# A new order of the rounds in the first stage of a gated cross-attention kernel, and both score products of batch 0 ahead of their exponentials

## The chip, the cores and the metric

The kernel runs on one core of a Trainium2 chip. The metric is the device time of one execution in microseconds, as the median of several runs. A core has five engines with queues of their own, which run in order and wait for each other at semaphores: TensorE (PE, matmuls into the accumulator memory PSUM, eight banks of 512 float32 words a partition), VectorE (DVE), ScalarE (ACT), GpSimd (POOL) and SyncE (SP, which issues transfers here).

## The reference

Two gated blocks on x (8 batches, 256 tokens, 128 wide), with a context of 1601 tokens a batch:

```python
x = x + tanh(g_xattn[0]) * L0_xattn(layernorm(x), ctx)      # proj = x@W + b; softmax(proj @ ctx^T) @ ctx, one head
x = x + tanh(g_ffn[0]) * L0_ffn(layernorm(x), packed, ...)  # x to 8 bits by its row's maximum, times ternary weights
x = x + tanh(g_xattn[1]) * L1_xattn(layernorm(x), ctx, ctx, mask, ...)  # 16 heads of 8, masked keys left out
x = x + tanh(g_ffn[1]) * L1_ffn(layernorm(x), ...)          # top-2 of 8 experts, gelu(x@w0) * (x@w1) @ wo
```

The first two lines, and the queries, keys and values of the third, are the first stage of the kernel, which the change is about.

## The kernel before

The first stage handles one batch a round, in `round_(b, p)` of each engine; p is the parity of b, which picks one of two buffers. Rounds 0 to 2 and the last are written out in Python, 3 to 6 are a hardware loop. The order of the calls in `round_` is the order in the engine's queue; nothing reorders it. A round works on three batches at once:

- Batch b, its softmax: `scores(b, q, p)` is the product of the projected tokens of half q with the 1601 context columns (float32, four matmuls into PSUM banks 0 to 3, `S_ps`); VectorE takes the row maximum (`maximum`, L981), ScalarE the exponential (`softmax`, L758) and TensorE transposes the result in 13 tiles through banks 4 and 5 (`transposes`, L1530), which ScalarE copies out (`drain_probs`, three copies) and VectorE (`drain_rest`, the fourth). `keys` and `values` of the later head attention follow in the same two banks. The second score product overwrites the first, so it waits for the first one's exponential (`exp_done`).
- Batch b-1, its output: `product` multiplies the 13 transposed tiles with the context tiles (L1545, bank 6, `O_ps`), `back_O` turns the result back, `residual1` adds it to x, and `moments` and `quantise` (L1017 to L1029) make the 8-bit tokens xq.
- Batch b-2, its ternary layer: `quantised_T` transposes xq (L1561), `drain_xq` copies it, `linear` multiplies by the ternary weights (L1567) and adds to x; then a LayerNorm (`moments_c`, GpSimd's `rstd_c`, `normalise_c`), `tokens_c` and, a round on, `queries`.

For the next batch `tokens_T(b+1)`, `drain_xnT`, `project` and ScalarE's `drain_proj` make the projected tokens; all four go through a half of bank 7 (`M_ps`), which `linear` uses too. GpSimd splits keys and queries into three bfloat16 parts (`split_keys`, `split_queries`), which SyncE stores.

TensorE's calls in a round of the loop stood in this order, here without their conditions:

```python
scores(b, 0, p); queries(b - 3); transposes(b - 1, 1, b, 0)
quantised_T(b - 2)                       # waits for xq_ready
product(b - 1, 1 - p, 0, KT // 2); linear(b - 2); product(b - 1, 1 - p, KT // 2, KT)
tokens_T(b + 1); scores(b, 1, p); project(b + 1); back_O(b - 1)
transposes(b, 0, b, 1); tokens_c(b - 2); keys(b, p); values(b, p)
```

The mask is tested on the way: VectorE folds it in rounds 1 and 2 (`check`), TensorE counts its last 400 columns in round 2 (`count_masks`, 16 matmuls into bank 6), VectorE copies and judges the counts (`count_masks`, `check_counts`), and the flag decides which head attention follows. SyncE stores a row made of the counts (`mask_rows`).

After round 7 a ramp finishes the products of batches 6 and 7 and mixes in the first 42 score units of the head attention: a unit is one matmul of 400 keys (L1671) and its row maximum on VectorE (L1194), in a ring of PSUM banks, in which TensorE may be a few units ahead. The head attention, the output projection and the experts follow.

The functions that the change touches, with the lines of the profile:

## Time and profile before

| what | before |
|---|---|
| median of 3 runs (lowest, highest) | 692.02 us (687.92, 694.41) |
| the profiled execution, and its span | 693.53 us, 691.8 us |
| mean granted clock of TensorE, as a share of 2.4 GHz | 0.908 |
| busy: TensorE, VectorE, ScalarE, GpSimd | 572.4, 417.9, 261.7, 126.3 us |
| S(b,1), the second score product of batches 3 and 7, starts | 107.13, 203.07 us |

The span runs from the first to the last instruction; what the execution takes beyond it lies around it. The rounds end near 211 us of the span, the ramp near 261. Rows of a timeline show the start, the duration (of several instructions in a row: together), the engine, the line of the kernel, the operation with its output and inputs, and in brackets how long the engine had been idle and who released it.

### The profile page before, as it was taken

Reading aid. Unit: us, or ns where it says so; the run is one execution under the profiler, and the core shown is the slowest. Engines: PE = TensorE matmul, PEld = TensorE weight load, DVE = VectorE, ACT = ScalarE, POOL = GpSimd, SP = SyncE. Lnnn points to the kernel's source line nnn. Section 1 sums busy time; section 2 is a strip of 40 time slices with the busy share of each in tenths; the row PEclk is TensorE's granted clock in tenths of the full one; section 3 lists DMA queues with packets and bytes.
Section 4 is the critical chain, followed back from the end, with each engine's and each line's share of the span. In section 5 each row is a group of like instructions: output and inputs, shape, how many; then the busy total and the mean of one; then the engine's idle time right before and its main releaser. Section 6 shows DMA issues by size and latency. Waiting matters only on the chain.

```text
span 691.8 us, 9371 instructions
## 1 busy us (share of the span) xinstructions
PE 572.4 (83%) x2922; PEld 292.2 (42%) x2950; DVE 417.9 (60%) x949; ACT 261.7 (38%) x389; POOL 126.3 (18%) x180
## 2 busy tenths in 40 slices
PE   3687879778987579999999999966346899999988
PEld 1364646555665223333333333235223444444456
DVE  1678577677566887787787786025689322222223
ACT  1332223233323006666666766842013422222211
POOL 1245063254234320000000000014203000000021
PEclk9998889999998758999999999995559999999999
DMA  7082124325611001121121120300000011122002
GB/s 286 6 317 83 51 83 128 101 83 165 180 59 59 23 26 32 32 62 31 33 62 30 31 61 1 130 1 1 0 1 0 0 64 65 64 67 104 20 0 62
DMA packets 31011, 45.03 MB, mean 65 GB/s; under 512 B 3064, under 2 KB 27264, under 8 KB 29824
## 3 DMA queue, kind: packets, MB, share of 16 engines
q1 hardware_dynamic: 30256, 40.76, 18.4%
q10 hardware_dynamic: 720, 3.83, 1.5%
q8 instruction: 19, 0.31, 0.2%
q14 instruction: 16, 0.13, 0.1%
HBM read 35.26 MB, written 9.12 MB: 64 GB/s over the span
## 4 chain that ended last, share of the span: by engine, by line
PE 38%; issue 25%; DVE 22%; DMA 6%; ACT 4%; SPq 3%; POOL 2%; DVEq 0%; POOLq 0%; ACTq 0%
PE PS L1545 8%; PE PS L1793 6%; PE PS L1778 5%; PE PS L1671 5%; PE PS L1510 3%; DVE low L1194 3%; DMA high<-mask_rows 3%; PE PS L1999 2%; ACT high L852 2%; DMA high<-in_mask_head_dram 2%; DVE high L1017 2%; DVE qscale L1023 2%; ACT low L750 1%; PE PS L1803 1%; DVE high L1026 1%
## 5 line engine op out<-in xcount | busy, mean ns | idle before, releaser
L1194 DVE TENSOR_REDUCE low<-PS 128x1 f32<-128x400 f32 x256 | 139.8, 569 | 31.4 <-PE PS L1671 28.6
L852 ACT ACTIVATE high<-PS 100x1024 f32<-100x1024 f32 x128 | 124.9, 1024 | 36.7 <-PE PS L1778 36.7
L1671 PE MATMUL PS<-high 125*128 125x400 bf16 x256 | 89.4, 358 | 11.4 <-DVE low L1194 6.5
L1793 PE MATMUL PS<-high 100*32 100x256 f32 x1024 | 81.0, 390 | 0.9 <-ACT low L842 0.6
L1454 DVE TENSOR_TENSOR high<-PS,high 128x512 f32<-128x512 f32 x40 | 27.7, 692 | 77.2 <-PE PS L1958 77.2
L1778 PE MATMUL PS<-high 128*128 128x512 bf16 x228 | 71.5, 385 | 3.3 <-ACT high L852 1.2
L1545 PE MATMUL PS<-low 128*128 128x256 f32 (+1 forms) x208 | 62.0, 464 | 4.9 <-DVE cnt L1105 4.9
L1671 PEld LDWEIGHTS PS<-high 125*128 125x128 bf16 x256 | 25.3, 99 | 74.7 <-DVE low L1194 35.8
L1545 PEld LDWEIGHTS PS<-low 128*128 128x128 f32 (+1 forms) x208 | 48.1, 238 | 13.5 <-issue 5.0
L1510 PE MATMUL PS<-low 128*128 128x512 f32 (+1 forms) x128 | 52.5, 556 | 1.4 <-ACT low L758 0.8
L915 ACT ACTIVATE high<-PS 128x512 f32<-128x512 f32 x40 | 23.9, 597 | 69.3 <-PE PS L1954 69.2
L1954 PE MATMUL PS<-high,low 128*128 (+1 forms) x80 | 41.7, 602 | 1.1 <-ACT high L906 1.1
L1793 PEld LDWEIGHTS PS<-high 100*32 100x32 f32 x1024 | 20.9, 108 | 48.4 <-issue 42.3
L981 DVE TENSOR_REDUCE nmax<-PS 128x1 f32<-128x1601 f32 (+1 forms) x16 | 29.1, 1819 | 19.5 <-PE PS L1510 19.4
L1958 PE MATMUL PS<-high,low 128*128 (+1 forms) x80 | 40.9, 592 | 0.0
L1940 PE MATMUL PS<-high,low 128*128 128x512 f32 x80 | 40.9, 592 | 0.0
L758 ACT ACTIVATE low<-PS,nmax 128x1601 f32<-128x1601 f32 x16 | 25.5, 1593 | 39.5 <-DVE nmax L981 39.5
L665 POOL TENSOR_TENSOR high<-high,zero 100x512 f32<-100x512 f32 x8 | 8.3, 1040 | 163.2 <-PE PS L1793 163.1
L1510 PEld LDWEIGHTS PS<-low 128*128 128x128 f32 x128 | 25.3, 209 | 28.8 <-issue 26.4
L1530 PE MATMUL PS<-ident,low 128*128 128x128 f32 (+1 forms) x208 | 31.1, 282 | 4.5 <-ACT low L750 3.1
L750 ACT ACTIVATE low<-PS 128x512 f32<-128x512 f32 x48 | 27.3, 597 | 17.4 <-PE PS L1530 17.4
L725 POOL TENSOR_TENSOR high<-low,zero 128x512 f32<-128x512 f32 x8 | 8.2, 1040 | 135.9 <-ACT low L925 129.7
(212 smaller groups left out, 757.7 us busy)
## 6 DMA issues: line engine op xcount, KB each, us to landing
low<-in_experts_dram SPq DMA_DIRECT2D x8, 1080.0 KB, 5.0
low<-in_ctx_tiles_dram SPq DMA_DIRECT2D x8, 832.0 KB, 5.4
low<-in_ctx_cols_dram SPq DMA_DIRECT2D x8, 800.5 KB, 4.7
high<-k_parts SPq DMA_DIRECT2D x32, 150.0 KB
high<-q_parts SPq DMA_DIRECT2D x32, 96.0 KB
high<-in_mask_head_dram ACTq DMA_DIRECT2D x1, 2400.0 KB, 12.9
k_parts<-high SPq DMA_DIRECT2D x8, 300.0 KB, 2.4
k_parts<-high SPq DMA_DIRECT2D x8, 200.0 KB, 2.6
```

The costliest lines, as they stand in the source:

```text
L750: nc.scalar.activation(probT[:, lo:hi, 128 * q:128 * q + 128], bank_.rearrange("p (t q) -> p t q", q=128), ACT.Copy).then_inc(drained, 1)
L852: nc.scalar.activation(probs8[0:TP, h % 8, :], ST[h % 2][0:TP, :], ACT.Exp).then_inc(P_ready, 1)
L1194: nc.vector.tensor_reduce(nm[p][:, at:at + 1], ring.bank(k)[:, 0:TAIL], AX.X, ALU.max, negate=True).then_inc(ring_drained, 1)
L1510: last = nc.tensor.matmul(S_ps[:, lo:hi], projT[p][:, 128 * q:128 * q + 128], ctxT[p][:, lo:hi], start=True, stop=True)
L1530: last = nc.tensor.transpose(bank_[0:rows, 128 * n:128 * n + 128], prob[q][:, 128 * t:128 * t + rows], ident[:, :])
L1545: last = nc.tensor.matmul(O_ps[:, 0:S], ctxN[p][0:rows, t, :], probT[0:rows, t, :], start=t == 0, stop=t == KT - 1)
L1671: nc.tensor.matmul(claim(ring)[:, 0:TAIL], qaug[p][0:RN, pair, r, 128 * q:128 * q + 128], kaug[p][0:RN, pair, :], start=True, stop=True).t ...
L1778: last = nc.tensor.matmul(ST[h % 2][:, 2 * S * n:2 * S * n + 2 * S], kflat[p][:, key:key + LW], qaug[p][:, pair, :, :].rearrange("p r s -> ...
L1793: last = nc.tensor.matmul(PV[32 * j:32 * j + 32, :], vaug[p][:, t, h, :], probs8[0:TP, slot, at:at + S], start=t == 0, stop=t == 3)
L1940: nc.tensor.matmul(bank[4 + p], wexp[p][:, at:at + 128], hid[k], start=c == 0, stop=False).then_inc(hid_used, 1)
L1954: nc.tensor.matmul(bank[k], wexp[p][:, 128 * c:128 * c + 128], rhs, start=True, stop=True).then_inc(a_filled, 1)
L1958: nc.tensor.matmul(bank[2 + k], wexp[p][:, at:at + 128], rhs, start=True, stop=True).then_inc(b_filled, 1)
```

## The change

In a round TensorE now runs tiles 0 to 8 of the product ahead of `quantised_T`, and splits the rest around `linear`; `scores(b, 1)` comes ahead of `tokens_T(b + 1)`, and `project` between the second and the third group of transposes. ScalarE and VectorE follow (`drain_proj` between the copies, `normalise_c` ahead of `drain_xnT`). The mask count and its copy move to the end of round 2, the judging behind `quantise`; SyncE's store of the mask row moves behind round 3. In round 0 the score product of the second half goes to banks 4 to 7 (`S_next`), right behind the first, and both exponentials run before any transpose; VectorE's constant fills move to the very start and the LayerNorm of the other 12 token tiles behind `drain_xnT(1)`. In the ramp the product is split among units. No operation is added or left out.

The diff, cut to its core; of SyncE, ScalarE and VectorE:

```diff
+        S_next = PS[:, 2048:2048 + K]
...
+            round_(2, 0, True, True, False, True, True)
+            round_(3, 1, True, True, True, True, True)
             sp.wait_ge(maskrow_ready, 1)
             sp.dma_start(maskrow_dram, maskrow[:, :]).then_inc(maskrow_saved, 16)
-            round_(2, 0, True, True, False, True, True)
-            round_(3, 1, True, True, True, True, True)
...
-                nc.scalar.activation(prob[q][:, :], S_ps, ACT.Exp, bias=nmax[:, ds(u, 1)],
+                src = S_next if isinstance(u, int) and u == 1 else S_ps
+                nc.scalar.activation(prob[q][:, :], src, ACT.Exp, bias=nmax[:, ds(u, 1)],
...
+                if known and b == 0:
+                    softmax(0, 1)
                 if not known or 1 <= b < B + 1:
                     drain_O(b - 1)
+                if not known or b < B:
+                    if not known or b >= 1:
+                        act.wait_ge(O_filled, b)
+                    drain_probs(b, 0, b, 1, 0, 2)
                 if not known or b < B - 1:
                     drain_proj(b + 1, 1 - p)
                 if not known or b < B:
+                    drain_probs(b, 0, b, 1, 2, 3)
                     if not known or b >= 1:
-                        act.wait_ge(O_filled, b)
-                    drain_probs(b, 0, b, 1)
-                    softmax(b, 1)
+                        softmax(b, 1)
                     keys(b)
...
+            for k in range(2):
+                nc.vector.memset(kaug_words[k], ONES).then_inc(consts2_ready, 1)
             dve.wait_ge(x_loaded, 16)
             ln(0, 4)
...
                 if known and b == 0:
                     normalise(1)
-                    dve.wait_ge(xrest_loaded, 16)
-                    ln(4, NT)
-                    ternary()
-                    for k in range(2):
-                        nc.vector.memset(kaug_words[k], ONES).then_inc(consts2_ready, 1)
+                    maximum(0, 1)
...
+                if prev2:
+                    normalise_c(b - 2)
                 if nxt:
                     drain_xnT(b + 1)
...
                 if known and b == 0:
                     dve.wait_ge(rest_loaded, 16)
-                    dve.wait_ge(rstd_ready, 2)
+                    dve.wait_ge(xrest_loaded, 16)
+                    ln(4, NT)
+                    ternary()
```

Of TensorE, a round and the ramp:

```diff
-                if not (isinstance(u, int) and u == 0):
+                known = isinstance(u, int)
+                if not known or u >= 2:
                     pe.wait_ge(exp_done, u)
...
+                if prev:
+                    product(b - 1, 1 - p, 0, 9)
                 if prev2:
                     quantised_T(b - 2)
...
                 if prev:
-                    product(b - 1, 1 - p, 0, KT // 2)
+                    product(b - 1, 1 - p, 9, 12)
                 if prev2:
                     linear(b - 2)
                 if prev:
-                    product(b - 1, 1 - p, KT // 2, KT)
+                    product(b - 1, 1 - p, 12, KT)
+                if cur:
+                    scores(b, 1, p)
+                if known and b == 0:
+                    pe.wait_ge(exp_done, 2)
                 if nxt:
                     tokens_T(b + 1)
...
-                if cur:
-                    scores(b, 1, p)
-                if nxt:
-                    project(b + 1)
                 if prev:
                     back_O(b - 1)
                 if cur:
-                    transposes(b, 0, b, 1)
+                    transposes(b, 0, b, 1, 0, 2)
+                if nxt:
+                    project(b + 1)
+                if cur:
+                    transposes(b, 0, b, 1, 2, 4)
...
             units(2)
+            product(B - 1, 1, 0, 3)
+            units(1)
+            product(B - 1, 1, 3, 6)
+            units(1)
+            product(B - 1, 1, 6, 9)
             quantised_T(B - 2)
-            product(B - 1, 1, 0, KT // 2)
+            product(B - 1, 1, 9, 12)
+            linear(B - 2)
             units(1)
-            linear(B - 2)
-            product(B - 1, 1, KT // 2, KT)
+            product(B - 1, 1, 12, KT)
```

TensorE's queue in round 2, from the end of the transposes of batch 1 to those of batch 2, before: the mask count (L1597), the xq transpose (L1561), the product (L1545) around the ternary product (L1567), tokens_T (L1494), S(2,1) (L1510), project (L1499), back_O (L1554).

```order
L1597 MATMUL PS<-high,sel 8x400 x16
L1561 MATMUL PS<-identb,high 128x128 x2
L1545 MATMUL PS<-low 128x256 x6
L1567 MATMUL PS<-ternT,high 128x128 x2
L1545 MATMUL PS<-low 128x256 x7
L1494 MATMUL PS<-ident,low 128x128 x2
L1510 MATMUL PS<-low 128x512 x3
L1510 MATMUL PS<-low 128x65
L1499 MATMUL PS<-low,first_sb 128x256
L1554 MATMUL PS<-ident,low 128x128 x2
```

The same stretch after the change, whose lines are numbered anew (product L1557, xq transpose L1573, ternary product L1579, scores L1521, tokens_T L1503, project L1508, transposes L1542):

```order
L1557 MATMUL PS<-low 128x256 x9
L1573 MATMUL PS<-identb,high 128x128 x2
L1557 MATMUL PS<-low 128x256 x3
L1579 MATMUL PS<-ternT,high 128x128 x2
L1557 MATMUL PS<-low 128x256
L1521 MATMUL PS<-low 128x512 x3
L1521 MATMUL PS<-low 128x65
L1503 MATMUL PS<-ident,low 128x128 x2
L1566 MATMUL PS<-ident,low 128x128 x2
L1542 MATMUL PS<-ident,low 128x128 x8
L1508 MATMUL PS<-low,first_sb 128x256
```

And right behind it to the end of round 2, with the last transposes, tokens_c (L1587), the mask count (L1609), keys (L1597) and values (L1602):

```order
L1542 MATMUL PS<-ident,low 128x128 x4
L1542 MATMUL PS<-ident,low 65x128
L1587 MATMUL PS<-ident,high 128x128 x2
L1609 MATMUL PS<-high,sel 8x400 x16
L1597 MATMUL PS<-low,rest_sb 128x400
L1602 MATMUL PS<-rest_sb,low 100x128 x4
```

Nine product tiles have moved ahead of the xq transpose, S(2,1) ahead of tokens_T, project into the transposes, and the count to the front of the keys.

VectorE's queue in round 2 between the moments of batch 0's second LayerNorm (L1054) and the residual of batch 1 (L998), before: drain_xnT (L967), normalise_c (L1061), check_counts (L1110 to L1114), the maximum of S(2,1) (L981).

```order
L1054 BN_AGGR mvC<-statsC 128x2 x2
L967 COPY low<-PS 128x256
L1061 TENSOR_SCALAR high<-x_sb,mvC,rstdC 128x128 x2
L1110 TENSOR_SCALAR maskrow<-cnt 8x400
L1111 SCALAR_TENSOR_TENSOR cntv<-cnt 8x400
L1112 TENSOR_REDUCE cmin<-cntv 8x1
L1113 TENSOR_REDUCE cmin<-cnt 8x1
L1114 TENSOR_TENSOR bad<-cmin 8x1
L981 TENSOR_REDUCE nmax<-PS 128x1
L990 RECIPROCAL rgate<-rsum 128x2
```

And after (moments L1064, normalise_c L1071, drain_xnT L976, maximum L991):

```order
L1064 BN_AGGR mvC<-statsC 128x2 x2
L1071 TENSOR_SCALAR high<-x_sb,mvC,rstdC 128x128 x2
L976 COPY low<-PS 128x256
L991 TENSOR_REDUCE nmax<-PS 128x1
L1000 RECIPROCAL rgate<-rsum 128x2
```

normalise_c now stands right behind the moments and ahead of drain_xnT, and check_counts has left this place.

VectorE's queue in round 0 from the maximum of S(0,0) (L981) to that of S(1,0), before: normalise (L961), the LayerNorm of the other tiles (L947, L950), the ternary weights (L973, L976), the constant fills (L1133), drain_xnT, the maximum of S(0,1), drain_rest (L986) and the values (L1072).

```order
L981 TENSOR_REDUCE nmax<-PS 128x1
L961 TENSOR_SCALAR low<-x_sb,meanvar,rstd 128x128 x2
L947 BN_STATS stats<-x_sb 128x6 x12
L950 BN_AGGR meanvar<-stats 128x2 x12
L973 TENSOR_SCALAR tern_i<-packed_sb 128x32 x4
L976 TENSOR_SCALAR ternT<-tern_i 128x128
L1133 MEMSET high 128x1664 x2
L967 COPY low<-PS 128x256
L981 TENSOR_REDUCE nmax<-PS 128x1
L986 COPY low<-PS 65x128
L1072 TENSOR_TENSOR high<-PS,rest_sb 100x512
```

And after (maximum L991, normalise L970, drain_xnT L976, LayerNorm L954 and L957, ternary L982 and L985, drain_rest L996):

```order
L991 TENSOR_REDUCE nmax<-PS 128x1
L970 TENSOR_SCALAR low<-x_sb,meanvar,rstd 128x128 x2
L991 TENSOR_REDUCE nmax<-PS 128x1
L976 COPY low<-PS 128x256
L954 BN_STATS stats<-x_sb 128x6 x12
L957 BN_AGGR meanvar<-stats 128x2 x12
L982 TENSOR_SCALAR tern_i<-packed_sb 128x32 x4
L985 TENSOR_SCALAR ternT<-tern_i 128x128
L996 COPY low<-PS 65x128
L1082 TENSOR_TENSOR high<-PS,rest_sb 100x512
```

The second maximum has moved up; the LayerNorm and the ternary weights stand between drain_xnT and drain_rest; the fills are the first two instructions of the queue.

## Rows read from the trace of the kernel before

**Rows 1.** Timeline of TensorE, round 4

```profile
115.18 2.91 PE L1510 MATMUL PS<-low 128*128 128x512 f32 x8
117.93 0.65 PE L1581 MATMUL PS<-high,rest_sb 128*128 128x256 f32 x2
118.42 2.40 PE L1530 MATMUL PS<-ident,low 128*128 128x128 f32 x13
123.92 0.28 PE L1561 MATMUL PS<-identb,high 128*128 128x128 bf16 x2 [3.11 <-DVE high L1029]
124.04 4.50 PE L1545 MATMUL PS<-low 128*128 128x256 f32 x12
...
128.49 3.24 PE L1545 MATMUL PS<-low 128*128 128x256 f32 x14
...
131.79 2.91 PE L1510 MATMUL PS<-low 128*128 128x512 f32 x8
```

**Rows 2.** Timeline of the other engines, round 4

```profile
116.12 1.71 DVE L1017 TENSOR_SCALAR high<-high,mvB,rstdB 128x128 f32<-128x128 f32 x2
...
121.61 0.61 POOL L602 TENSOR_TENSOR high<-high,zero 128x256 bf16<-128x256 f32 x1
...
123.79 1.81 DVE L981 TENSOR_REDUCE nmax<-PS 128x1601 f32 x1
...
125.73 1.60 ACT L758 ACTIVATE low<-PS,nmax 128x1601 f32<-128x1601 f32 x1 [4.73 <-DVE nmax L981]
...
130.98 0.71 POOL L598 TENSOR_TENSOR rstdC<-veC,neghalf 128x2 f32<-128x2 f32 x1
```

**Rows 3.** Windows: busy time (count) by engine, granted clock, DMA share, GB/s

```profile
20.90:24.90 4.00, 3.01 (x5) 1.37 (x6) 3.92 (x30) 1.38 (x2) 0.45 (x2) 0.61 0.00 0
53.30:56.50 3.20, 3.17 (x10) 2.46 (x11) 0.62 (x5) 1.12 (x3) 1.60 (x3) 0.50 0.00 0
80.60:82.90 2.30, 2.30 (x10) 1.24 (x9) 2.20 (x7) 0.00 (x0) 0.00 (x0) 1.00 0.04 10
124.00:128.40 4.40, 4.40 (x15) 3.49 (x16) 2.50 (x5) 1.69 (x2) 0.46 (x1) 0.61 0.01 4
128.50:134.50 6.00, 6.00 (x27) 4.14 (x25) 2.76 (x12) 0.38 (x1) 0.90 (x2) 1.00 0.27 64
```

**Rows 4.** Timeline of TensorE, S(2,1), S(3,1) and S(7,1)

```profile
79.61 2.91 PE L1510 MATMUL PS<-low 128*128 128x512 f32 x8
...
107.13 2.91 PE L1510 MATMUL PS<-low 128*128 128x512 f32 x8
...
203.07 3.01 PE L1510 MATMUL PS<-low 128*128 128x512 f32 x8
```

**Rows 5.** Timeline of TensorE, S(0,0), S(0,1) and S(1,0)

```profile
12.91 5.72 PE L1510 MATMUL PS<-low 128*128 128x512 f32 x8 [0.56 <-ACT low L763]
...
22.33 4.43 PE L1510 MATMUL PS<-low 128*128 128x512 f32 x8 [0.83 <-ACT low L758]
...
33.54 2.98 PE L1510 MATMUL PS<-low 128*128 128x512 f32 x8
```

**Rows 6.** Timeline, rounds 1 and 2: mask check, mask count, exponential of S(2,0)

```profile
46.15 4.10 DVE L1082 TENSOR_TENSOR high<-high 128x2400 int32<-128x2400 int32 x2 [1.37 <-DMA high<-in_mask_head_dram]
...
62.73 2.87 PE L1597 MATMUL PS<-high,sel 128*8 128x400 bf16 x16
...
69.99 1.59 ACT L758 ACTIVATE low<-PS,nmax 128x1601 f32<-128x1601 f32 x1 [6.72 <-DVE nmax L981]
```

**Rows 7.** Timeline, quantise of batch 1 and the exponential of S(3,0)

```profile
88.56 1.82 DVE L1017 TENSOR_SCALAR high<-high,mvB,rstdB 128x128 f32<-128x128 f32 x2
...
100.14 1.59 ACT L758 ACTIVATE low<-PS,nmax 128x1601 f32<-128x1601 f32 x1 [6.60 <-DVE nmax L981]
```

**Rows 8.** Timeline of the ramp: the xq transpose, and a score unit's maximum

```profile
218.28 0.39 PE L1561 MATMUL PS<-identb,high 128*128 128x128 bf16 x2 [3.95 <-DVE high L1029]
...
223.82 0.57 DVE L1194 TENSOR_REDUCE low<-PS 128x1 f32<-128x400 f32 x1 [4.24 <-PE PS L1671]
```

More of the change, by code:

```diff
@@ L742, in _, with drain_probs @@
             nc.scalar.activation(gates[:, :], gates_in, ACT.Tanh).then_inc(gates_ready, 1)
-            def drain_probs(b, q, bb, late):
-                for c in range(3):
+            def drain_probs(b, q, bb, late, first=0, end=3):
+                for c in range(first, end):
                     fill, filled, drained, bank_ = ((fills_A, TA_filled, TA_drained, TA), (fills_B, TB_filled, TB_drained, TB))[c % 2]
@@ L1153, in round_ @@
                     check(1)
-                if known and b == 2:
-                    check_counts()
-                if cur:
+                if cur and not (known and b == 0):
                     maximum(b, 1)
@@ L1167, in round_ @@
                     drain_xnC(b - 2)
+                if known and b == 2:
+                    count_masks()
                 if prev:
@@ L1176, in round_ @@
                     check(3)
+                if known and b == 2:
+                    check_counts()
             dve.wait_ge(gates_ready, 1)
@@ L1213, in _ @@
             drain_rest(B - 1, 1, B, 0)
-            units(2)
+            units(3)
             drain_xq(B - 2)
@@ L1218, in _ @@
             moments_c(B - 2)
-            units(1)
+            units(2)
             normalise_c(B - 2)
-            units(1)
             gate(B - 1)
@@ L1224, in _ @@
             moments(B - 1)
-            units(1)
+            units(2)
             drain_xnC(B - 2)
@@ L1237, in _ @@
             drain_xnC(B - 1)
-            units(QT * H - 15)
+            units(QT * H - 17)
             split_max(ramp, 0)
@@ L1520, in free_B, with transposes @@
                     pe.wait_ge(TB_drained, fills_B(b, k))
-            def transposes(b, q, bb, late):
-                pe.wait_ge(exp_done, 2 * b + (q + 1))
-                for c in range(4):
+            def transposes(b, q, bb, late, first=0, end=4):
+                if first == 0:
+                    pe.wait_ge(exp_done, 2 * b + (q + 1))
+                for c in range(first, end):
                     bank_, filled = ((TA, TA_filled), (TB, TB_filled))[c % 2]
@@ L1643, in round_ @@
                         pe.wait_ge(rest_loaded, 16)
+                    if known and b == 2:
+                        pe.wait_ge(x1_ready, 2)
+                        count_masks()
                     keys(b, p)
                     values(b, p)
+                    if known and b == 2:
+                        pe.wait_ge(cnt_read, 1)
             pe.wait_ge(ident_ready, 2)
@@ L1708, in _ @@
             queries(B - 1)
-            units(QT * H - 17)
+            units(QT * H - 19)
             maxT(ramp, 0)
```

19 lines of the change are left out of this document (7 added, 12 removed).

## Prediction

> **What bounds the kernel now.** I read the timeline of TensorE over one round of the first stage, then the other engines in the same stretch, then the same places in the irregular first rounds and in the ramp. S(b,q) is the score product of half q of batch b; S(b,1) is the mark by which I follow the rounds.
>
> In round 4 [rows 1] TensorE runs S(4,0) at 115.18 and the 13 transposes to 120.82, then stands 3.11 us for VectorE's quantised tokens (xq, batch 2). Only then come their transpose, half of the output product, the ternary product and the rest. The reader should look at the halves: 12 matmuls take 4.50 us after the stand, the 14 behind them 3.24 us. The windows [rows 3] say why: a granted clock of 0.61 in the first (mostly 1.2 GHz), 1.00 (2.4 GHz) in the second. So a stand costs itself and about 1.7 us more. On VectorE [rows 2] quantise runs from 116.12 to 123.8; the maximum of S(4,0), filled at 117.9, queues behind it, and its exponential runs on ScalarE from 125.73 to 127.4, hidden now, since S(4,1) starts only at 131.79. From S(3,1) at 107.13 to there the round takes 24.66 us, and the four rounds to S(7,1) at 203.07 take 95.9 [rows 4]. TensorE bounds them by its order, not by its work: without the stand and the slow clock a round holds about 19.7 us, worked out below.
>
> **The change part by part.**
>
> *Rounds 4 to 7.* New order: product tiles 0 to 8, xq transpose, tiles 9 to 11, ternary product, tile 12, S(b,1). At 0.22 us a matmul (3.08/14, the starts in [rows 1]) tiles 0 to 8 fill 4.0 us behind the transposes: xq arrives under cover. Next late is S(b,1), which overwrites what the exponential of S(b,0) reads. The loop is then: S(b-1,1) ends at 109.9, quantise's last step is out at 123.8 (13.9 us: maximum, residual, moments, values, quantise), maximum 1.81, exponential 1.6 with its accumulator read and the hand-overs 0.4, S(b,1) 2.75 (115.18 to 117.93). That is 20.5 us. TensorE's own loop: the 5.3 us from the end of S(3,1) to S(4,0) in [rows 1, 4], S 2.75, queries and transposes 2.9 (117.93 to 120.82), 26 matmuls 5.7, the two small products 0.3, S 2.75: 19.7 us. They are so close that the waits left are under 1 us, and I cost them at the full clock. Where quantise meets less of GpSimd's work TensorE's loop takes over, so I take 20.3 us a round: 4 x 20.3 = 81.2 against 95.9, **14.7 us** gained. The exponential's wait was covered by 4 us of product work; that cover is what the change uses up.
>
> Two moves inside the round: project(b+1) goes between the transposes and ScalarE's drain of it between the copies. The transposes wait for those copies anyway, so this is nothing. VectorE does normalise_c ahead of drain_xnT, and so waits for GpSimd's two steps, over at 131.7 [rows 2], about 1.1 us after the moments. That holds up the maximum of S(b,1) by some 0.7 us; what follows it needs TensorE's values, 5.3 us after S, so it is covered. The queues behind are drain_xnT, that maximum and everything TensorE gets from them; the cover ends 0.7 us on.
>
> *Beginning.* S(0,1) now follows S(0,0) without the first exponential, since banks 4 to 7 hold it. It is between 2.9 (rate of [rows 1]) and 5.72 us (S(0,0), [rows 5]); I take the 4.43 of the row at 22.33, the same product half slow. It ends at 22.9; its maximum runs 23.0 to 24.8, its exponential to 26.7. But no transpose may start before that, since it reads the banks that they write. tokens_T and drain_xnT end at 27.8, and only then comes the LayerNorm of the other tokens with the ternary weights, 20.9 to 24.9 [rows 3]: 4.0 us, to 31.8. Behind it in VectorE's queue is drain_rest, which frees the bank for keys(0). Keys and values take 3.2 us at the half clock (53.3 to 56.5 at 0.50, [rows 3]), so 1.6 at the full: S(1,0) at 33.7 to 35.4 against 33.54. I take +1. The constant fills cost nothing where they are now, before the first tokens are there; in the old place they stood ahead of drain_xnT(1), which the walk above no longer has.
>
> What the Trainium skill says here ("TensorE: Matmul & The Clock Gate", Part 1: The HAM clock gate) is that the default state is throttled and activity releases it. By that S(0,1), behind a busy S(0,0), would run full, 1.5 us under my term. This trace does not bear it out: S(0,0) stayed slow through 5.72 us of work without a gap, and the product at 22.33 still began slow, so I keep 4.43.
>
> *Round 1.* tokens_T(2) moves behind S(1,1), so drain_xnT(2) and the mask check behind it start about 48.6 and not at 46.15 [rows 6]; their 4.10 us stand between S(1,1) and its maximum. Before, they had waited for their DMA for 1.37 us. With the +1 the keys of round 1 start at 55.85 against 53.3 [rows 3]: **2.5 us lost** so far.
>
> *Round 2.* The exponential of S(2,0) was at 69.99 [rows 6]; all ahead of it (quantise(0), checks 2 and 3) comes 2.5 later, to 74.2. The product no longer stands for the mask count, so S(2,1) starts at 74.4 instead of 79.61 [rows 4]: **5.2 ahead**. The ternary product waits there for about 2.3 us, so I put 1.5 us (4.43 for 2.91) on S(2,1) as a slow product. The count, 2.87 us [rows 6], now lies between tokens_c and the keys, in front of S(3,0), with 0.4 of wait; quantise(1) starts near 88.0 (86.5 plus the 1.5) against 88.56 [rows 7].
>
> *Round 3.* From quantise(1)'s start to the end of the exponential of S(3,0) it was 13.3 us (88.56 to 101.8, [rows 7]); check_counts, 2.2 us of VectorE's window 80.6 to 82.9 [rows 3], has moved into this stretch. S(3,1) starts at 103.6 against 107.13: **3.5 ahead**; it too follows a stand, 1.5 us. The store of the mask row, which SyncE now issues behind the stores of round 3, and GpSimd's fills that wait for the flag parts lie over 10 us behind check_counts, and I cost them at nothing; without that cover SyncE's queue, with the next token tiles in it, would stand.
>
> *Ramp.* TensorE stood 3.95 us there for xq and VectorE 4.24 us for TensorE [rows 8]. The product is now split among score units. The ring lets only three units go before VectorE's first maximum at 218.9, so TensorE stands about 1.6 us still; the ternary product comes 1.8 us earlier and two more units (0.57 each) are done before quantise(7), which leaves the tail 1.1 us shorter. Bounds 0 and 4.2; I take **2.7**.
>
> Sum: 3.5 - 1.5 + 14.7 + 2.7 = **19.4 us**. The stages behind the ramp are untouched. The profiled execution took 693.53 us (span 691.8 and 1.7 around it), 1.5 above the median of the three runs: 674.1 for one like it, 672.6 against the median. I predict 672.5.
>
> **The rivals.**
>
> *The wait moves instead of going, and the clock with it.* TensorE then stands in front of S(b,1) where it stood in front of the product, and if the clock falls there too S(b,1) runs half slow, 1.5 us more in each of four rounds: 678.5. For it: the exponential's loop is the longer of the two, by 0.8. Against: the slow product of [rows 1] followed a stand of 3.11 us, and the one left here is under 1.
>
> *Better than forecast.* No slow S in rounds 2 and 3, S(0,1) at the full clock: 1.5 + 1.5 + 1.5, and 19.7 us in each round, 2.4 more: 666.
>
> *Quantise stretched.* In round 2 quantise and the maximum's hand-over needed 2.0 us more than in round 4 (88.56 to 100.14 against 116.12 to 125.73: 11.6 and 9.6), beside GpSimd's fills. If the shorter round puts more of GpSimd under each quantise, 2.0 x 4: 680.5; with the slow S of the first rival, 686.5, which nobody could tell from no change.
>
> The Trainium skill ("SBUF — State Buffer", Who interferes with whom) calls the port pair of the two engines an exclusive lock: who starts first holds it for the whole instruction. By that the price hangs on which starts first. I see both start by the same events and as far apart as before, so the sum stays; quantise clear of GpSimd would bring no more than TensorE's 19.7.
>
> *Slower.* GpSimd's rstdC stands behind split_queries in its queue. If that still runs when VectorE comes to normalise_c, drain_xnT, project, the second transposes, keys and values all stand. From 0.7 us of delay it costs TensorE time, and a stand brings the slow clock, 1.7 us [rows 1, 3]. Split_queries is four steps, the first 0.61 us [rows 2], so at most some 2.9 us late: 2.9 - 0.7 + 1.7 = 3.9 us in each of rounds 2 to 7, 23.4 in all, against the 19.4 gained: 696. It turns the sign from 2.2 us of delay a round (19.4/6 = 3.2). Against: split_queries began at 121.61 there and rstdC was over at 131.7, waiting for the moments alone.
>
> **How the numbers follow.** Forecast 0.54; first rival 0.20; better 0.12; stretched quantise 0.09 (half of it with the slow S); slower 0.05. The range must leave out no more than 0.2: 663 to 683 takes in the forecast with its ends (S(0,1) and the keys 1.5 under or 1.7 over, the ramp 1.5 under or 2.7 over), the first rival, the better case and half the stretched one. A measurement of this kernel tells about 1% from no change: below 685.1 is faster, above 698.9 slower. Faster 0.88 (forecast, first rival, better, the stretched one without its slow S less a little), same 0.09, slower 0.03 (most of the slower rival, 696, lies within 1%).
>
> **What would show it.** In the new trace: the xq transpose without a stand in rounds 3 to 7; S(b,1) starting within 1 us of the end of the exponential of S(b,0), 20 to 21 us apart; granted clock 1.00 over the product; keys(0) behind VectorE's LayerNorm near 32; keys of round 1 near 55.9; the count in front of keys(2); VectorE's drain_xnT ready before project. Wrong would be: S(b,1) waiting over 2 us, the product still at half clock, or TensorE standing at project.

## The result, and the profile after

The changed kernel took 672.85 us (median of 4 runs, 671.54 to 675.75), the kernel before 692.72 on the same chip: ratio 0.973, 95% interval 0.967 to 0.979. The forecast was 672.5. The profiled execution took 673.81 us (span 672.1, mean granted clock 0.916).

The timeline of TensorE after, round 4 (start, duration, engine, line, operation, idle time and releaser), answers to [rows 1]:

```profile
111.80 2.92 PE L1521 MATMUL PS<-low 128*128 128x512 f32 x8
114.56 0.65 PE L1593 MATMUL PS<-high,rest_sb 128*128 128x256 f32 x2
115.04 2.40 PE L1542 MATMUL PS<-ident,low 128*128 128x128 f32 x13
117.28 4.06 PE L1557 MATMUL PS<-low 128*128 128x256 f32 x18
121.18 0.28 PE L1573 MATMUL PS<-identb,high 128*128 128x128 bf16 x2
121.29 1.51 PE L1557 MATMUL PS<-low 128*128 128x256 f32 x6
122.64 0.28 PE L1579 MATMUL PS<-ternT,high 128*128 128x128 bf16 x2
122.75 0.65 PE L1557 MATMUL PS<-low 65*128 65x256 f32 x2
123.73 3.02 PE L1521 MATMUL PS<-low 128*128 128x512 f32 x8 [0.33 <-ACT low L760]
```

There is no stand ahead of the xq transpose, all 26 matmuls of the product run at the full rate (the timeline counts each of its 13 float32 tiles twice), and 0.33 us of wait is left in front of S(4,1). From S(3,1) to S(7,1) it is 83.33 us (81.2 forecast, 95.9 before). The first rounds are less smooth. The same view of S(0,0) with S(0,1), S(1,0), the keys of round 1, round 2's ternary product and S(2,1), the mask count, and round 3's ternary product and S(3,1), S(7,1); it answers to [rows 4, 5] and to the count in [rows 6]:

```profile
12.89 7.93 PE L1521 MATMUL PS<-low 128*128 128x512 f32 x16 [0.56 <-ACT low L765]
...
31.45 2.91 PE L1521 MATMUL PS<-low 128*128 128x512 f32 x8
...
52.80 1.70 PE L1597 MATMUL PS<-low,rest_sb 128*128 128x400 f32 x2 [5.69 <-DVE low L996]
...
69.87 0.28 PE L1579 MATMUL PS<-ternT,high 128*128 128x128 bf16 x2 [2.47 <-DVE high L1043]
...
71.19 4.71 PE L1521 MATMUL PS<-low 128*128 128x512 f32 x8 [0.55 <-ACT low L760]
...
79.36 2.87 PE L1609 MATMUL PS<-high,sel 128*8 128x400 bf16 x16
...
99.37 0.40 PE L1579 MATMUL PS<-ternT,high 128*128 128x128 bf16 x2 [3.38 <-DVE high L1043]
...
100.89 5.50 PE L1521 MATMUL PS<-low 128*128 128x512 f32 x8 [0.16 <-ACT low L760]
...
184.22 2.91 PE L1521 MATMUL PS<-low 128*128 128x512 f32 x8
```

S(2,1) is 8.4 us ahead of [rows 4], S(3,1) 6.2, S(7,1) 18.85. In rounds 2 and 3 a stand is left ahead of the ternary product, for VectorE's copy of the transposed xq (2.47 and 3.38 us), and the score products behind it run at about half speed: windows over S(2,1), S(3,1), and the product of round 4, with the columns of [rows 3], show granted clocks of 0.63, 0.53 and 1.00:

```profile
71.20:75.80 4.60, 4.60 (x9) 2.06 (x10) 1.49 (x9) 0.21 (x1) 0.91 (x2) 0.63 0.55 185
100.90:106.20 5.30, 5.30 (x8) 2.32 (x9) 1.51 (x9) 0.25 (x1) 0.90 (x2) 0.53 0.77 228
117.30:121.20 3.90, 3.90 (x20) 3.34 (x20) 3.80 (x7) 0.32 (x1) 3.13 (x6) 1.00 0.42 132
```

### The profile page after: what moved, and what is told of

Read it like the earlier page. It is cut to its first block, busy times and chain, and to the rows that moved or that the text cites. A ratio compares the mean times of both kernels' runs of the same rounds, so it can differ in the third digit from the quotient of the medians.

```text
span 672.1 us, 9401 instructions
## 1 busy us (share of the span) xinstructions
PE 566.0 (84%) x2950; PEld 285.7 (43%) x2950; DVE 417.2 (62%) x949; ACT 260.8 (39%) x389; POOL 125.7 (19%) x180
## 4 chain that ended last, share of the span: by engine, by line
PE 37%; issue 26%; DVE 21%; DMA 7%; SPq 3%; ACT 3%; POOL 2%; DVEq 0%; POOLq 0%; ACTq 0%
PE PS L1817 6%; PE PS L1802 5%; PE PS L1521 5%; PE PS L1690 5%; PE PS L1557 4%; DMA high<-mask_rows 3%; DVE low L1204 3%; PE PS L2023 2%; DMA high<-in_mask_head_dram 2%; DVE nmax L991 2%; PE PS L1597 1%; SPq L435 1%; SPq L437 1%; PE PS L1827 1%; PE PS L1602 1%
## 5 line engine op out<-in xcount | busy, mean ns | idle before, releaser
L1690 PE MATMUL PS<-high 125*128 125x400 bf16 x256 | 89.7, 360 | 14.3 <-DVE low L1204 8.9
L1802 PE MATMUL PS<-high 128*128 128x512 bf16 x256 | 77.8, 385 | 1.1 <-ACT high L859 0.9
L1521 PE MATMUL PS<-low 128*128 128x512 f32 (+1 forms) x128 | 54.3, 573 | 2.1 <-ACT low L760 1.6
L1557 PE MATMUL PS<-low 128*128 128x256 f32 (+1 forms) x208 | 49.8, 387 | 0.0
L1557 PEld LDWEIGHTS PS<-low 128*128 128x128 f32 (+1 forms) x208 | 38.1, 191 | 4.5
L1521 PEld LDWEIGHTS PS<-low 128*128 128x128 f32 x128 | 26.0, 213 | 32.5 <-issue 27.6
L991 DVE TENSOR_REDUCE nmax<-PS 128x1 f32<-128x1601 f32 (+1 forms) x16 | 29.1, 1818 | 9.9 <-PE PS L1521 9.6
L1542 PE MATMUL PS<-ident,low 128*128 128x128 f32 (+1 forms) x208 | 31.7, 287 | 2.7 <-ACT low L751 1.3
```

Of the source, the lines that this page charges most:

```text
L991: nc.vector.tensor_reduce(nmax[:, ds(u, 1)], src, AX.X, ALU.max, negate=True).then_inc(max_done, 1)
L1521: last = nc.tensor.matmul(dst[:, lo:hi], projT[p][:, 128 * q:128 * q + 128], ctxT[p][:, lo:hi], start=True, stop=True)
L1542: last = nc.tensor.transpose(bank_[0:rows, 128 * n:128 * n + 128], prob[q][:, 128 * t:128 * t + rows], ident[:, :])
L1557: last = nc.tensor.matmul(O_ps[:, 0:S], ctxN[p][0:rows, t, :], probT[0:rows, t, :], start=t == 0, stop=t == KT - 1)
L1690: nc.tensor.matmul(claim(ring)[:, 0:TAIL], qaug[p][0:RN, pair, r, 128 * q:128 * q + 128], kaug[p][0:RN, pair, :], start=True, stop=True).t ...
L1802: last = nc.tensor.matmul(ST[h % 2][:, 2 * S * n:2 * S * n + 2 * S], kflat[p][:, key:key + LW], qaug[p][:, pair, :, :].rearrange("p r s -> ...
```

## The experiments

Times are medians with the ratio to the kernel before on the same chip and its 95% interval; the starts are from the profiled execution of each.

| run | us | ratio | S(2,1) | S(3,1) | S(7,1) |
|---|---|---|---|---|---|
| before | 692.72 | 1 | 79.61 | 107.13 | 203.07 |
| changed | 672.85 | 0.973 (0.967, 0.979) | 71.19 | 100.89 | 184.22 |
| e1_stand_filled | 685.41 | 0.9865 (0.9843, 0.9887) | 78.17 | 104.77 | 195.59 |
| e2_order_alone | 676.41 | 0.9739 (0.9718, 0.9761) | 79.48 | 102.71 | 184.35 |
| e3_xq_first | 684.30 | 0.9841 (0.9813, 0.9869) | 74.28 | 104.49 | 197.87 |
| e4_warm_start | 674.62 | 0.9722 (0.9693, 0.9752) | 71.20 | 99.20 | 182.00 |
| e5_old_count | 673.61 | 0.9718 (0.9673, 0.9762) | 77.77 | 102.94 | 183.80 |
| e6_old_start | 674.38 | 0.9710 (0.9666, 0.9755) | 73.10 | 102.78 | 186.07 |
| e7_fills_clear | 663.33 | 0.9551 (0.9508, 0.9594) | 69.03 | 93.53 | 173.48 |
| e8_mask_early | 669.98 | 0.9663 (0.9615, 0.9711) | 66.40 | 96.40 | 179.62 |
| e9_all_moves | 658.22 | 0.9485 (0.9457, 0.9512) | 62.94 | 86.03 | 166.18 |
| e10_old_ramp | 677.10 | 0.9750 (0.9715, 0.9784) | 70.86 | 100.55 | 184.11 |
| e11_warm_long | 674.61 | 0.9685 (0.9633, 0.9738) | 71.69 | 102.39 | 185.96 |
| e12_old_middle | 671.09 | 0.9667 (0.9643, 0.9690) | 70.08 | 100.50 | 184.15 |

One trace does not settle 1 or 2 us: e4, e10 and e11 have the changed kernel's rounds from round 1 on, and their S(7,1) lies at 182.00, 184.11 and 185.96, mostly because S(2,1) took 3.02, 4.71 and 5.70 us.

The theory: TensorE's stand for xq and the half clock behind it were the loss, and the order of the product recovers both. The rivals: the gain is from the beginning, from the count's move, or from the other moves inside the round.

### Is the slow product the stand's doing?

```diff
+                if not known or b >= 3:
+                    pe.wait_ge(x1_ready, b - 1)
+                    for _ in range(6):
+                        nc.tensor.matmul(O_ps[:, 0:S], projT[p][:, 0:128], ctxT[p][:, 0:S], start=True, stop=True)
                 if prev2:
                     quantised_T(b - 2)
```

> The kernel before, with six needless matmuls (128x256, float32, into the bank that the product overwrites) ahead of the xq transpose in rounds 3 to 7; their result is not used. Theory (the slow first half of the product comes from the stand, by the clock): they fill 2.7 us of stands of 4.89, 3.11, 3.22, 1.85 and 1.80 us, the 12 matmuls behind the stand take 2.8 us and not 4.1 to 4.5, each of rounds 4 and 5 is about 1.5 us shorter, rounds 6 and 7 0.5 to 0.8 (the fill is longer than their stand), in all 4 to 6 us less than before: ratio 0.991 to 0.994. Rival (the product is slow there for its data or for what the other engines do beside it): the first half stays at 4.1 to 4.5 us and the time is that of before or up to 2 us more.

The timeline of TensorE in e1, round 4: the six needless matmuls (12 entries), the xq transpose and the first part of the product:

```profile
118.30 2.76 PE L1617 MATMUL PS<-low 128*128 128x256 f32 x12
121.58 0.28 PE L1561 MATMUL PS<-identb,high 128*128 128x128 bf16 x2 [0.53 <-DVE high L1029]
121.70 2.81 PE L1545 MATMUL PS<-low 128*128 128x256 f32 x12
```

and the window over that product:

```profile
121.70:124.30 2.60, 2.60 (x14) 2.25 (x13) 2.46 (x5) 0.91 (x1) 0.42 (x1) 1.00 0.00 0
```

The same 12 matmuls that took 4.50 us at a granted clock of 0.61 [rows 1, 3] take 2.81 at 1.00. In round 3, where 2.30 us of the stand is left, they still take 4.41 (5.44 before). Rounds 4 to 7 take 90.82 us for 95.94, 5.1 less. The median of the whole kernel falls by 9.3 us for more work, beyond the 4 to 6 expected: the traces place 2.4 more up to S(3,1) and 0.8 in the ramp, and about 1 us nowhere. In rounds 6 and 7 the needless work overran the stands (1.85 and 1.80 us) by 0.9 each; with that added back, the clock is worth 6.9 us in rounds 4 to 7, about half of the 14.3 that the order brings there (next).

### Is the order of the product enough?

Of before, with only this changed, and the changed kernel with only this undone:

```diff
-                if prev2:
-                    quantised_T(b - 2)
...
                 if prev:
-                    product(b - 1, 1 - p, 0, KT // 2)
+                    product(b - 1, 1 - p, 0, 9)
+                if prev2:
+                    quantised_T(b - 2)
+                if prev:
+                    product(b - 1, 1 - p, 9, 12)
```

> The kernel before, with nothing changed but the order of the product, the xq transpose and the ternary product in the rounds. Theory (the order of the product is the main term): S(3,1) to S(7,1) takes 82 to 85 us, not 95.9, and the time falls by 13 to 17 us, ratio 0.976 to 0.982; tokens_T, still ahead of S(b,1), waits for VectorE's linear and costs about 0.6 us a round. Rival (the gain needs the other moves too, S(b,1) ahead of tokens_T and project inside the transposes): half of it at most, ratio 0.988 or more.

> The changed kernel, with the xq transpose ahead of the product again. Theory: the stand is back (2.9 us in rounds 4 and 5, about 1.4 in 6 and 7, 5 in round 3), with the half clock behind it; S(b,1) starts 3 to 4.5 us later a round, 13 to 18 us in all: 686 to 691 us, ratio to before 0.991 to 0.999. Rival (beginning, count and the other moves made the gain): under 5 us lost, 678 at most, ratio 0.979.

Order alone: S(3,1) 4.4 us ahead of before, rounds 4 to 7 in 81.64 us (14.3 less), S(7,1) at 184.35, where the whole change has 184.22. That is the gain of the rounds; the ramp comes on top (e10). With the order undone S(7,1) is 13.65 us later, at the low end of the 13 to 18 expected. The time, 684.3, is short of the 686 expected: the profiled execution, from which the starts come, took 687.27, the longest of four. The stands are back; timeline of TensorE in e3, rounds 4 and 7:

```profile
121.20 0.29 PE L1573 MATMUL PS<-identb,high 128*128 128x128 bf16 x2 [2.76 <-DVE high L1039]
121.33 4.50 PE L1557 MATMUL PS<-low 128*128 128x256 f32 x12
...
191.91 0.28 PE L1573 MATMUL PS<-identb,high 128*128 128x128 bf16 x2 [1.44 <-DVE high L1039]
192.03 2.81 PE L1557 MATMUL PS<-low 128*128 128x256 f32 x12
```

In round 7 a stand of 1.44 us left the clock alone (before, 1.80 us in that round cost it), and from S(6,1) to S(7,1) only 1.4 us came back where I expected 3 or more.

### What the other parts are worth

e5, the count ahead of the product of round 2 again (VectorE's copy and judging go back likewise):

```diff
                 if known and b == 2:
+                    pe.wait_ge(x1_ready, 1)
+                    count_masks()
                     pe.wait_ge(ternT_ready, 1)
+                    pe.wait_ge(cnt_read, 1)
```

> The changed kernel, with the mask count, its copy and its judging back at their places of before. Theory (what the count's move gains ahead of S(2,1), it gives back behind it): S(2,1) starts 7 to 8 us later than in the changed kernel (78 to 79.5), S(3,1) within 2.5 us of it, S(4,1) and S(7,1) within 1 us, and the time is the same, ratio to before 0.972 to 0.976. Rival (the reckoning of the prediction, by which most of it stays: 5.2 us at S(2,1), 3.5 at S(3,1)): 3 us or more lost at the end, 0.978 or more.

As the theory had it: S(2,1) is 6.6 us later, S(3,1) 2.05, S(7,1) 0.4 earlier, the time the same. The timeline of TensorE in e5: the product of round 2 behind the count, and the ternary product of round 3:

```profile
70.30 5.58 PE L1557 MATMUL PS<-low 128*128 128x256 f32 x18 [6.48 <-issue]
...
101.44 0.29 PE L1579 MATMUL PS<-ternT,high 128*128 128x128 bf16 x2 [0.40 <-DVE high L1043]
```

With the count at its old place TensorE counts for 2.87 us ahead of the product and then stands 6.48 us, until VectorE has copied the counts (the view names no releaser; the copy is over at 70.2); so the mark S(2,1) moves. In the changed kernel the count lies behind S(2,1), and the judging, 2.7 us of VectorE's queue, ahead of the maximum of S(3,0) and of the copy of xq: there TensorE stands 3.38 us in round 3 (0.40 in e5), and S(3,1) takes 5.50 us at a low clock (in e5 3.01). What was won ahead of S(2,1) is lost behind it.

e6, batch 0 as before; its core:

```diff
-                if not known or u >= 2:
+                if not known or u >= 1:
                     pe.wait_ge(exp_done, u)
-                dst = S_next if known and u == 1 else S_ps
+                dst = S_ps
```

> The changed kernel, with batch 0 as before: S(0,1) in banks 0 to 3 behind the first exponential, the LayerNorm of the other tokens, the ternary weights and the fills at their old places. Theory (the beginning is worth little, since the keys of round 1 wait for the mask check, which waits for its transfer): S(1,0) starts 1 to 2 us later (32.5 to 33.5), the keys of round 1 within 1 us, S(2,1) to S(7,1) within 1 us, the time within 1 us: ratio 0.972 to 0.976. Rival (the whole of the 2.1 us at S(1,0) reaches the end): 0.977 or more.

Here my theory fell: S(1,0) is 2.2 us later, and 1.9 of it is still there at S(2,1), S(3,1) and S(7,1). The median (0.9710) doesn't separate that from nothing. Over all traces S(1,0) lies at 31.45 to 32.6 with the new beginning (33.5 in e7) and 32.5 to 33.6 with the old one; the keys and values right ahead of it take 1.6 us in the changed kernel and 3.2 in e3, e7, e8 and e12. So the beginning is worth some 1 to 2 us, and that they reach the end rests on this one pair of traces.

e12, three moves inside the rounds undone, of which TensorE's:

```diff
-                if cur:
-                    scores(b, 1, p)
                 if nxt:
                     tokens_T(b + 1)
...
+                if cur and not (known and b == 0):
+                    scores(b, 1, p)
+                if nxt and not (known and b == 0):
+                    project(b + 1)
                 if prev:
                     back_O(b - 1)
```

> The changed kernel, with three moves inside the rounds from 1 on undone: tokens_T ahead of S(b,1), project ahead of back_O (and ScalarE's drain of it ahead of the copies), normalise_c behind drain_xnT. Theory (by subtraction: the order of the product alone brought S(7,1) 18.7 us ahead, the beginning 1.9, the count -0.4, all together 18.85, so these moves cost about 1.4): S(7,1) starts 0.5 to 2 us earlier than the changed kernel's 184.22, the time is 1 to 2 us less, ratio to before 0.969 to 0.973. Rival (they do nothing, as the prediction had it for two of them, and the rest of the subtraction is what the parts take from each other): within 0.5 us of 184.22. Third (they help): S(7,1) 1 us later or more, 0.975 or more.

S(7,1) at 184.15: as far as one trace tells they do nothing, as the rival said. Its profiled execution is 2.9 us shorter than the changed kernel's (span 669.2 for 672.1), and 2.7 of that lie behind the ramp. The 1.3 us that are missing in the sum of the parts (18.7 + 1.9 - 0.4 = 20.2 for 18.85) are less than the traces differ among themselves, and no run here splits them.

e10, the ramp of before:

```diff
-            product(B - 1, 1, 0, 3)
-            units(1)
...
             quantised_T(B - 2)
+            product(B - 1, 1, 0, KT // 2)
```

> The changed kernel, with the ramp of before. Theory (the forecast's term): the stand of 3.5 to 4 us for the quantised tokens is back, from S(7,1) to the copy of the maxima behind the last unit it takes 2 to 3 us more than the changed kernel's 46.9, and so the time, ratio to before 0.975 to 0.978. Rival (the units that now run ahead only run there and not later, and VectorE bounds the ramp): within 0.7 us, 0.972 to 0.974.

The stand is back (3.60 us, [rows 8] has 3.95), and the splitting of the maxima behind the last unit starts 50.50 us after S(7,1), against 46.87: 3.6 us, and the span of the profiled execution is longer by as much (675.7 for 672.1). The ratios of the medians (0.975 and 0.973) overlap.

### Does S(0,0) run slowly for what came before it?

```diff
+            for _ in range(20):
+                nc.tensor.transpose(S_ps[:, 0:128], ident[:, :], ident[:, :])
             pe.wait_ge(first_loaded, 16)
             tokens_T(0)
```

> The changed kernel, with 20 needless transposes of the identity (128x128, float32, into a bank that S(0,0) overwrites) on TensorE ahead of the first tokens; their result is not used. Theory (S(0,0) is slow because TensorE had done next to nothing before it): both score products of batch 0 take 5.8 us and not 7.93, everything behind is 2.1 us earlier until the mask check, and 1 to 2 us of it reach the end. Rival (they are slow for their data: the transfers move 432 GB/s in the first 2 us of them): 7.9 us as without, and the same time.

e11 adds behind them:

```diff
+            pe.wait_ge(x_loaded, 16)
+            for _ in range(3):
+                nc.tensor.matmul(S_ps[:, 0:512], ident[:, :], x_sb[:, 0:4, :].rearrange("p t d -> p (t d)"), start=True, stop=True)
```

> The changed kernel, with the 20 needless transposes of the warm start and three needless 512-column products (float32, the first tokens through the identity) behind them, up to the first transposed tokens. Theory (S(0,0) is slow for what TensorE did before it, and the warm start broke off 3.4 us too early): both score products of batch 0 take 5.8 to 6.3 us and not 7.3 to 8.7, the first exponential comes 1.5 to 2 us earlier. Rival (slow for their data, while the transfers of the context move 420 GB/s): 7.3 us or more, and a start that is up to 1 us later where the needless work overruns.

e4: both products of batch 0 take 8.21 us, no faster (7.26 to 8.66 in the runs with the new beginning and no warm-up); its S(7,1) at 182.00 comes mostly from S(2,1), which ran in 3.02 us there, not 4.71, behind a stand of 2.16. In e11 the warm-up worked and was lost again. TensorE's timeline:

```profile
9.91 0.41 PE L1503 MATMUL PS<-ident,low 128*128 128x128 f32 x2 [0.85 <-DVE low L970]
10.84 0.70 PE L1508 MATMUL PS<-low,first_sb 128*128 128x256 f32 x2 [0.52 <-DVE low L976]
12.10 7.51 PE L1521 MATMUL PS<-low 128*128 128x512 f32 x16 [0.56 <-ACT low L765]
```

and its windows:

```profile
9.00:12.00 3.00, 1.17 (x5) 0.50 (x4) 1.03 (x3) 0.43 (x1) 0.04 (x1) 1.00 1.03 430
12.00:15.00 3.00, 2.90 (x4) 1.36 (x5) 0.00 (x0) 0.23 (x2) 0.00 (x0) 0.55 1.01 419
```

The projection takes 0.70 us (1.22 without the warm-up) while the transfers move 430 GB/s, so the transfers alone don't slow it; then, after 9 to 12 with TensorE busy 1.17 us of 3, the granted clock is 0.55 over 12 to 15, the first 3 us of S(0,0). My figure of 5.8 to 6.3 missed: the two products take 7.51, as the rival had it, and nothing is left at S(1,0) (31.80). The low clock speaks against the rival's reason. That it was the short waits in the chain of tokens, projection and scores (0.85, 0.52 and 0.56 us) that cost the clock is the likely reading; no run takes them away.

### What the change left lying

e7, GpSimd's fills (constants for the head attention) away from quantise:

```diff
+            pool.wait_ge(xnT_ready, 1)
+            blank_queries(0)
+            blank_queries(1)
...
+                if isinstance(b, int) and b in (3, 4):
+                    if b == 3:
+                        pool.wait_ge(bad_ready, 1)
+                    pool.wait_ge(xnC_ready, b - 1)
+                    blank_values(b - 3)
```

> The changed kernel, with GpSimd's fills moved away from VectorE's quantise: the two of the queries' operands (5.1 us each) into round 0 behind the first transposed tokens, those of the values' operands (1.8 us and 0.2) in rounds 3 and 4 behind normalise_c. Theory (a VectorE step that meets a fill waits until it is over: 2.21 us for a step on 128x2 in batch 0, 2.53 in batches 1 to 3, where the same step takes 0.39 to 0.94 elsewhere): no step on 128x2 over 1.2 us, quantise 1.6 to 2.5 us shorter in batches 0 to 3, S(3,1) 3 to 4.5 us earlier, and 4 to 6 us at the end: ratio 0.964 to 0.968. Rival (those steps are long for another reason, the splits or the transfers): they stay at 2.2 to 2.5, and the time at 0.972 to 0.975.

VectorE and GpSimd in the changed kernel, batch 1 (first two rows, a step of quantise on 128x2 and the fill beside it) and batch 2 (the other two):

```profile
87.59 2.53 DVE L1033 TENSOR_SCALAR qscale<-qscale 128x2 f32<-128x2 f32 x1
88.30 1.81 POOL L576 MEMSET high<- 128x2048 f32 x1
...
115.19 2.53 DVE L1033 TENSOR_SCALAR qscale<-qscale 128x2 f32<-128x2 f32 x1
115.89 1.80 POOL L586 MEMSET high<- 100x2048 f32 x1
```

and the same step of batches 1 and 2 in e7:

```profile
83.74 0.80 DVE L1036 TENSOR_SCALAR qscale<-qscale 128x2 f32<-128x2 f32 x1
...
105.36 0.79 DVE L1036 TENSOR_SCALAR qscale<-qscale 128x2 f32<-128x2 f32 x1
```

In the changed kernel each step ends within 0.05 us of the fill; in e7 it is over in 0.8. The step of batch 1 starts at 87.59, while the last instruction of GpSimd's split_keys still runs (87.41 to 88.36), and is held through the fill right behind that too. The Trainium skill's page "SBUF — State Buffer", in "Who interferes with whom", says that VectorE in its two-port modes and GpSimd shut each other out for a whole instruction; the trace agrees in what it shows, the blocking, while no row tells the mode of the step. The gain is 10.7 us at S(7,1), twice what I expected, and 7.4 of it lie ahead of S(3,1): besides 1.7 us in each of batches 1 to 3, the stands for the transposed xq go (0.98 us is left in round 3), S(2,1) and S(3,1) run at the full clock (3.02 and 3.01 us), and from round 4 on S(b,1) waits no longer.

e8, the mask's transfers earlier, as below, and the first two steps of its check ahead of the tokens' copy of round 1, where VectorE stands 3.53 us for TensorE in the changed kernel:

```diff
+            act.dma_start(maskB, mask_tail.rearrange("p (t k) -> p t k", t=NT)).then_inc(maskB_loaded, 16)
+            act.dma_start(maskA, mask_head.rearrange("p (t k) -> p t k", t=NT)).then_inc(maskA_loaded, 16)
             round_(0, 0)
```

> The changed kernel, with the mask's two transfers issued ahead of round 0 on ScalarE's queue and the first two steps of its check ahead of the tokens' copy of round 1, where VectorE stands for 3.5 us. Theory (the keys of round 1 stand 5.69 us behind a check that waits for its transfer): the check runs from about 41.5, the keys start at 48.9 to 49.3 and not 52.80, S(2,1) 3 to 4 us earlier, and 2 to 4 us reach the end: ratio 0.967 to 0.971. Rival (the earlier transfers hold up the context tiles of round 1, or the rounds behind absorb it, as with the count): within 1 us, 0.972 to 0.975.

The keys start at 49.58 and not 52.80 (0.3 later than expected), S(2,1) is 4.8 us ahead, S(7,1) 4.6, beyond the 2 to 4 expected: nothing behind absorbed it in this trace. The medians alone don't tell it from the changed kernel (intervals 0.9615 to 0.9711 and 0.967 to 0.979).

e9, both, the count and its judging in round 1, and the last steps of the mask's check behind normalise_c of round 2; of TensorE:

```diff
+                    if known and b == 1:
+                        pe.wait_ge(projT_ready, 3)
+                        count_masks()
                     keys(b, p)
```

> The changed kernel with the fills moved (the second one behind the normalised tokens of batch 1) and the mask early, and besides the mask count in round 1, where TensorE waits for the keys' bank (in bank 7), its judging ahead of the values of round 1, and the last steps of the check behind normalise_c of round 2. No operation is added or left out. Theory (the first rounds are bound by VectorE's chain, and every one of these lay on it): S(2,1) starts at 63 to 66 us, S(3,1) 20 to 21 behind it, the rounds behind at 19.9 to 20.1, S(7,1) at 164 to 168: 16 to 20 us before the changed kernel's 184.22, the time 653 to 658 us, ratio to before 0.941 to 0.949. Rival (the gains of the two runs apart don't add, as with the count): no better than the fills alone, 0.955.

S(2,1) 62.94, S(7,1) 166.18, 18.0 us ahead of the changed kernel; S(3,1) is 23.1 us behind S(2,1) and not 20 to 21, since project of round 2 stands 2.31 us for VectorE. The median is 658.2 us, ratio 0.9485, at the slow edge of the range: it beats both kernels, by 2.5% the changed one. The last of its starts (S(5,1) to S(7,1)), full speed and no wait:

```profile
126.12 2.91 PE L1524 MATMUL PS<-low 128*128 128x512 f32 x8
...
146.20 2.91 PE L1524 MATMUL PS<-low 128*128 128x512 f32 x8
...
166.18 2.91 PE L1524 MATMUL PS<-low 128*128 128x512 f32 x8
```

The 20.0 us a round are what TensorE's own queue takes, with waits of 0.62 us for ScalarE's copy and 0.52 to 0.67 for VectorE's in it, which none of these moves touches.

## Why the prediction was right, point by point

- **Rounds 4 to 7** (forecast 14.7): 14.3 by the order alone. In the changed kernel 12.6, or 15.2 without the 2.6 of the slow S(3,1), which was a term of its own: the intervals are 22.84 us with it, then 20.64, 19.86 and 19.99 (20.3 forecast). The waits in front of S(b,1) are 0.33, 0.52, 0 and 0, at the full clock: the first rival didn't come.
- **Beginning and round 1** (forecast 2.5 lost): one step was wrong, the price of S(0,1). Behind a busy S(0,0) it was put at half slow, 4.43 us, and it took 2.8, as the two maxima released by S(0,0) and S(0,1) show (first two rows; the third is the mask check):

```profile
18.05 1.83 DVE L991 TENSOR_REDUCE nmax<-PS 128x1 f32<-128x1601 f32 x1 [7.01 <-PE PS L1521]
...
20.86 1.83 DVE L991 TENSOR_REDUCE nmax<-PS 128x1 f32<-128x1601 f32 x1 [0.47 <-PE PS L1521]
...
45.61 4.10 DVE L1092 TENSOR_TENSOR high<-high 128x2400 int32<-128x2400 int32 x2 [0.25 <-DMA high<-in_mask_head_dram]
```

The two products took 7.93 us and not 10.15, and the keys of round 0 ran at the full clock (other runs show that this is luck), so that S(1,0) came 2.1 us earlier instead of 0.2 to 1.9 later. The rule of the Trainium skill that I set aside there ("TensorE: Matmul & The Clock Gate", Part 1: throttled by default, released by activity) had it right: the row at 22.33 followed an idle engine, and S(0,1) no longer does. The rest of the walk held: keys(0) waited for drain_rest behind VectorE's LayerNorm (1.65 us), the mask check started 14.2 us behind S(1,0) (14.1 forecast), only 0.25 of it for its transfer, and the keys of round 1 21.35 (21.3 forecast), so they start at 52.80 and not 55.85. e6 has 1.9 us of this at the end; e8 shows what was left in it.
- **Round 2** (S(2,1) 5.2 ahead): 8.4, for the 3 us of the beginning; by the same walk.
- **Round 3** (3.5 ahead, 1.5 of slow S(3,1)): 6.2 ahead, and 2.6 for the slow S. Net 3.6 for 2.0. The walk along VectorE's queue held: from quantise(1) at 84.67 it took 16.2 us to S(3,1), 15.6 forecast, and the rest of the lead is the beginning's again. The slow S(3,1) was sized at 1.5 and cost 2.6. But the only cause that the prediction names for the lead is the count's move, and that is wrong: e5 shows the count to be worth nothing at the end, and e2 that the order of the product alone, by which the stand of 4.89 us for xq in round 3 goes, brings S(3,1) 4.4 us ahead. The walk never names that stand.
- **Moves inside the round**: nothing, as said (e12). The stretch of quantise was as before and didn't grow. That quantise clear of GpSimd would bring no more than TensorE's own loop held in rounds 4 to 7 (79.95 us in e7, 20.0 a round); but I took the stretch as given in the first rounds, where most of e7's 10.7 us lie, more than half of the change.
- **Ramp** (2.7, bounds 0 and 4.2): 2.6 against before, from S(7,1) to the maxima's splitting 46.87 for 49.49 us; 3.6 against the old ramp behind the new rounds (e10). The stand left is 1.52 us, at 200.28.
- **Untouched stages** (0): 1.8 us slower in this execution. TensorE's timeline where the last stage begins, before and then after:

```profile
667.24 2.02 PE L1992 MATMUL PS<-ident,high 128*128 128x128 f32 x8 [1.90 <-POOL high L725]
669.11 2.58 PE L1999 MATMUL PS<-high 128*128 128x256 f32 x8
```

```profile
646.08 2.02 PE L2016 MATMUL PS<-ident,high 128*128 128x128 f32 x8 [1.90 <-POOL high L726]
647.95 3.78 PE L2023 MATMUL PS<-high 128*128 128x256 f32 x8
```

The same stand, the same work, and the clock came back 1.2 us later in this group. From the maxima's splitting to the end of the span it is 439.2 us before, 441.0 after, and 438.3 to 441.4 in the other runs: 3 us of the time lie in stages that none of these kernels touches.

So the main term, the order, was right in mechanism and size, and the total came so close by sums that offset each other, which is luck: up to S(3,1) 2.7 us more than forecast (the beginning too dear by 3), rounds 4 to 7 0.5 more, against 1.1 more for the slow S(3,1) and 1.8 in a tail that no part of the change touches.

## What to carry to other kernels

When the order of a queue changes, a mark in the middle of the program moves for two reasons, time won and work passed over it; only a mark behind all that moved tells them apart, and undoing parts one at a time shows which part the gain belongs to. A difference smaller than such a mark moves from trace to trace (here 2 us) needs more than one trace. A stand of TensorE can cost more than its length, since the products behind it may run at half speed: useful work in it pays twice, and even needless work paid 9 us here. Before moving work, look for a step of a few elements that takes 2.5 us: the engine beside it is telling what to move instead.

## What the runs showed of the hardware

- A VectorE tensor_scalar on 128x2 float32 took 2.53 us beside a GpSimd fill of 1.80 us and 0.80 or 0.79 without one; the reciprocal of the same size took 0.17 in both kernels. Two normalising steps of 0.6 us together took 4.86 beside GpSimd's casts of 2.85 each.
- Whether a stand costs the clock is not fixed by its length: stands of 1.80 and 1.50 us were followed by 12 matmuls in 4.50 us, one of 1.44 by the same in 2.81; S(2,1) took 4.71 us behind a stand of 2.47 in the changed kernel, and 3.02 behind one of 2.16 in e4.
- In 12.90 to 15.00 of the changed kernel's trace, at the start of S(0,0), three matmuls took 2.10 us, in 18.80 to 20.80 seven took 2.00, and the profile gives a granted clock of 1.00 for both; the granted clock of the first stretch of this trace does not account for its speed.
